# Three unrolled loops rolled up, and record loads one step nearer to their use

## The chip, the cores and the metric

The kernel runs on one core of one Trainium2 chip. The metric is the device time of an execution in microseconds, lower being better; it is given as the median of several runs. A profile of one execution shows what each engine did: TensorE (PE, with its weight loads as PEld), VectorE (DVE), ScalarE (ACT), GpSimd (POOL) and SyncE (SP), which here only starts transfers. A name with a q behind it (SPq, ACTq, DVEq) is the engine's sequencer, which handles waits, register operations, branches and the starting of transfers.

## What is computed

Four layers work on x of 4 x 512 x 64 x 64, each added to its input after a group norm. The essence of the reference:

```python
def step(carry, inp):                       # layer 0, 256 chunks of 16 tokens, in order
    W1c, b1c = carry
    xq, xk, xv, et = inp
    Z1 = xk @ W1c + b1c
    grad = _ln_l2_bwd(Z1, xv - xk, g, bb)
    Attn1 = jnp.tril(xq @ xk.swapaxes(-1, -2))
    b1_bar = b1c - jnp.tril(et) @ grad
    Z1_bar = xq @ W1c - et * Attn1 @ grad + b1_bar
    W1n = W1c - (last_eta * xk).swapaxes(-1, -2) @ grad
    b1n = b1c - (last_eta * grad).sum(-2, keepdims=True)
    return ((W1n, b1n), xq + _ln(Z1_bar, g, bb, EPS_IN))
# layers 1 and 3: y = irfft2(mlp(rfft2(x)) * rfft2(x)), the mlp complex, two layers, 4 groups of 128 channels
# layer 2: x * s, s a gate per channel from box means of x
x = x + L0(gn(x)); x = x + L1(gn(x)); x = x + L2(gn(x)); x = x + L3(gn(x))
```

## The kernel before

The kernel is a sequence of stages in float32. `opening` folds weights. `project` makes q, k, v and the learning rates of all tokens and writes *records* (k, v, rate) and queries to device memory. `scan_and_read` carries out the recurrence of layer 0 and, some steps behind it, reads its result, applies the output projection and writes x1. `fourier_forth` transforms x1, mixes in the spectrum and keeps the spectra; small stages turn layer 2 into factors per channel; `fourier_back` does layer 3 and the inverse transform.

Each engine has its own program, and all order between engines is by semaphores. A `Signal` counts events; `sig.at(step, n)` is the count to be waited for at event n of a step, an affine function of the step.

*The scan.* 256 steps (`at.s`), one per chunk of 16 tokens, eight to a `Place.p`, sixteen to a `Place.v`. A step handles four images in two groups of two (g = 0, 1). For each group TensorE computes z (`project_k`, L2281 and L2288), ScalarE squares and takes roots (L1969, L1972), VectorE computes the gradient in a chain of small operations (L2139 to L2165), TensorE updates the state (`update`, L2300), and ScalarE copies it out (L1962). GpSimd makes the bias sums and the gradients to be stored (L1892 to L1911). A record is 392 KB, in a ring of four buffers; `turn_keys` (L2271) transposes the keys of the *next* step's record and is a record's first use. It stands in an even step between `update` of group 1 and z of group 1, in an odd step behind `update` of group 0. The reading of a tile of 128 tokens of one image is spread over the steps: in odd steps the query is turned and keys are multiplied with queries, in even steps bias, state and weighted gradients are added (L2311 to L2330); the output projection (L2369) fills both.

SyncE's program for a step is, in this order: wait for both groups' updates (L1847), start a record load (L1812), then an image load and an output store (odd steps) or a query load (even steps), then for each group wait for its gradients and store them (L1857), and in even steps two loads of a tile's gradients (L1870). A wait in this queue holds up all transfers behind it.

*The transforms.* Each handles 16 units, one image and 128 channels. TensorE transposes, multiplies with the transform's matrix (L536 and L542 forth, L922 and L930 back) and mixes channels; ScalarE empties the transposes, VectorE the products. In the forward transform VectorE also does 32 box sums a unit (`box_of_last`, L410), whose results go to `amps[:, u]`.

*Loops.* In `project` each engine runs a hardware loop over the first three images (`eng.Fori`, L1291), and the fourth is written out. The scan and both transforms are written out completely: their `loop` is a Python loop, so every count and address is a constant of the program.

Of the kernel before, what the change touches and what calls it, by code (L numbers as in the profile page):

```python
# [14 lines left out]
B, C, H, W = 4, 512, 64, 64  # L15
# [112 lines left out]
def fourier_forth(nc, name, x_in, s_out, weights, biases, d, coef, chan_stats, block_sums):  # L128
# [18 lines left out]
    with ExitStack() as ctx:  # L147
# [70 lines left out]
        def loop(body):  # L218
            for u in range(UNITS):
                body(u, u // 2, u % 2, u % CT, u == UNITS - 1)  # L220
# [10 lines left out]
        def _(sp):  # L231
# [13 lines left out]
            def unit(u, k, rows, following):  # L245
                if rows:
                    sp.wait_ge(turned_ps.sem, turned_ps.at(u, PRE))
                    load(u + 2, k)
                if following:
                    store(u - 1, 1 - k, col_sb.at(u, SYM + 1))  # L250
# [7 lines left out]
            for u in range(UNITS):  # L258
                unit(u, u % 2, u + 2 < UNITS, u > 0)
# [5 lines left out]
        def _(pool):  # L265
# [38 lines left out]
            loop(unit)  # L304

        @block.scalar
        def _(act):
# [73 lines left out]
            loop(unit)  # L381
# [14 lines left out]
        def _(dve):  # L396
# [89 lines left out]
            loop(unit)  # L486
# [45 lines left out]
        def _(pe):  # L532
# [101 lines left out]
            loop(unit)  # L634
# [7 lines left out]
def fourier_back(nc, name, s_in, x_out, weights, biases, d, coef):  # L642
# [8 lines left out]
    with ExitStack() as ctx:  # L651
# [59 lines left out]
        def loop(body):  # L711
            for u in range(UNITS):
                body(u, u // 2, u % 2, u % CT, u == 0)
# [10 lines left out]
        def _(sp):  # L724
# [28 lines left out]
            for u in range(UNITS):  # L753
                unit(u, u % 2, u > 0, u + 2 < UNITS)
# [5 lines left out]
        def _(pool):  # L760
# [40 lines left out]
            loop(unit)  # L801

        @block.scalar
        def _(act):
# [52 lines left out]
            for u in range(UNITS):  # L857
                unit(u, u // 2, u % 2, u % CT, u == 0, u == UNITS - 1)
# [4 lines left out]
        def _(dve):  # L863
# [49 lines left out]
            loop(unit)  # L913
# [4 lines left out]
        def _(pe):  # L918
# [82 lines left out]
            loop(unit)  # L1001
# [600 lines left out]
def scan_and_read(nc, T, d, x_in, rec, q_in, grad, x_out, chan_stats):  # L1602
# [15 lines left out]
    with ExitStack() as ctx:  # L1618
# [176 lines left out]
        def loop(eng, body):  # L1795

            for v in range(SC // 2 + 1):
                for p in range(2):
                    for c in range(8):
                        body(Place(v, p, c), v < SC // 2)  # L1800
# [9 lines left out]
        def _(sp):  # L1810
# [26 lines left out]
            for s in range(3):  # L1837
                load_record(s, s)
# [3 lines left out]
            def body(at, scan):  # L1842
                s, c, v, p = at.s, at.c, at.v, at.p
                if scan:

                    for g in range(GR):
                        sp.wait_ge(state_ps[g].sem, state_ps[g].at(s, 0))  # L1847
                    load_record((c + 3) % RING, s + 3)
# [25 lines left out]
            for r in range(RING):  # L1874
                sp.wait_ge(rec_in[r].sem, rec_in[r].at(SC * 2 + (r < 3), 0))
# [827 lines left out]
```

## Time and profile before

| | |
|---|---|
| median of three runs | 5496.87 us (5495.77 to 5500.2) |
| the profiled execution | 5496.87 us |
| its span, first to last instruction | 5494.8 us |
| busy in the span | PE 5182.9, PEld 3981.5, DVE 4161.1, ACT 2608.8, POOL 2700.2 us |
| mean granted clock of TensorE | 0.978 |
| instructions | 134571 |
| stages, about | opening and projection to 1557 us, scan to 3797, forward transform 3830 to 4640, backward 4710 to 5495 |

Busy shares are averages over the span; a stage has to be looked at by itself. Matmuls are pipelined, and their ends are modelled, so what counts on PE are its gaps.

### The profile page before, as it was taken

Reading aid. Unit: us, or ns where it says so; the run is one execution under the profiler, and the core shown is the slowest. Engines: PE = TensorE matmul, PEld = TensorE weight load, DVE = VectorE, ACT = ScalarE, POOL = GpSimd, SP = SyncE. Lnnn points to the kernel's source line nnn. Section 1 sums busy time; section 2 is a strip of 40 time slices with the busy share of each in tenths; the row PEclk is TensorE's granted clock in tenths of the full one; section 3 lists DMA queues with packets and bytes.
Section 4 is the critical chain, followed back from the end, with each engine's and each line's share of the span. In section 5 each row is a group of like instructions: output and inputs, shape, how many; then the busy total and the mean of one; then the engine's idle time right before and its main releaser. Section 6 shows DMA issues by size and latency. Waiting matters only on the chain. (4 is left out here: it accounts for less than half of the span.)

```text
span 5494.8 us, 134571 instructions
## 1 busy us (share of the span) xinstructions
PE 5182.9 (94%) x44534; PEld 3981.5 (72%) x44534; DVE 4161.1 (76%) x14714; ACT 2608.8 (47%) x7573; POOL 2700.2 (49%) x4382
## 2 busy tenths in 40 slices
PE   5999999999969999999999999997999997799998
PEld 2444444444438888888888888886899986699998
DVE  4766667656558888888888888885888888566665
ACT  0111111111136777777777777773555554454454
POOL 1444444444436666666666666662454443333332
PEclk8999999999969999999999999998999999899999
DMA  4434444433324444444444444443122211221221
GB/s 185 167 121 156 152 139 152 136 124 126 128 88 121 129 127 126 127 127 130 127 127 127 128 127 128 126 128 132 75 94 79 94 79 49 90 94 78 86 87 78
DMA packets 599449, 644.80 MB, mean 117 GB/s; under 512 B 172980, under 2 KB 503100, under 8 KB 587868
## 3 DMA queue, kind: packets, MB, share of 16 engines
q1 hardware_dynamic: 440844, 491.84, 27.7%
q10 hardware_dynamic: 157904, 144.22, 7.8%
q8 instruction: 366, 6.00, 0.5%
q14 instruction: 335, 2.74, 0.2%
HBM read 357.96 MB, written 278.00 MB: 116 GB/s over the span
## 5 line engine op out<-in xcount | busy, mean ns | idle before, releaser
L1592 PE MATMUL proj_ps<-proj_w_sb,proj_h 128*128 128x512 f32 x3072 | 1345.2, 596 | 0.0
L1592 PEld LDWEIGHTS proj_ps<-proj_w_sb,proj_h 128*128 128x128 f32 x3072 | 576.6, 190 | 741.3 <-issue 722.4
L1495 DVE SCALAR_TENSOR_TENSOR proj_lin<-proj_ps,proj_rstd,proj_wbias_sb 128x512 f32<-128x512 f32 x384 | 283.4, 746 | 493.9 <-PE proj_ps L1592 488.3
L1900 POOL TENSOR_TENSOR scan_b_step<-scan_core,scan_rate_last 128x128 f32<-128x128 f32 x512 | 327.6, 640 | 595.0 <-DVE scan_core L2160 595.0
L2369 PE MATMUL scan_ps_y<-scan_o_t,proj_wo_sb 128*128 128x128 f32 x4096 | 566.2, 281 | 2.1 <-ACT scan_o_t L2003 2.1
L2369 PEld LDWEIGHTS scan_ps_y<-scan_o_t,proj_wo_sb 128*128 128x128 f32 x4096 | 496.7, 191 | 32.3 <-ACT scan_o_t L2003 2.6
L1410 POOL TENSOR_TENSOR proj_gk<-proj_rec,proj_gain_sb 128x256 f32<-128x256 f32 x256 | 181.2, 728 | 528.4 <-DVE proj_rec L1516 528.4
L1969 ACT ACTIVATE scan_square<-scan_ps_z 128x64 f32<-128x64 f32 x1024 | 219.1, 219 | 461.1 <-PE scan_ps_z L2288 457.4
L1404 POOL TENSOR_TENSOR proj_by_cos<-proj_lin,proj_rope 128x512 f32<-128x512 f32 x256 | 335.7, 1325 | 162.7 <-DVE proj_lin L1495 121.0
L2300 PE MATMUL scan_ps_w<-scan_step,scan_record 64*128 64x128 f32 x4088 | 354.2, 293 | 13.3 <-DVE scan_step L2165 12.3
L1962 ACT COPY scan_state_w<-scan_ps_w 128x512 f32<-128x512 f32 x480 | 278.7, 581 | 123.3 <-PE scan_ps_w L2300 122.2
L1908 POOL TENSOR_TENSOR scan_b_sum<-scan_b_step,scan_b_sum 128x128 f32<-128x128 f32 x512 | 317.5, 620 | 40.2
L2300 PEld LDWEIGHTS scan_ps_w<-scan_step,scan_record 64*128 64x128 f32 x4088 | 274.6, 190 | 44.2 <-DVE scan_step L2165 18.2
L280 POOL TENSOR_TENSOR fourier_spec<-fourier_prod 128x256 f32<-128x256 f32 (+1 forms) x144 | 130.5, 906 | 355.8 <-DVE fourier_prod L431 355.8
L410 DVE SCALAR_TENSOR_TENSOR fourier_boxes<-fourier_spec,fourier_tab 128x256 f32<-128x256 f32 (+3 forms) x544 | 302.5, 597 | 0.0
L542 PE MATMUL fourier_psD<-fourier_mats,fourier_turned 128*128 128x128 f32 x2148 | 291.9, 278 | 9.5 <-DVE fourier_spec L444 6.8
L782 POOL TENSOR_TENSOR fourier_spec<-fourier_prod 128x256 f32<-128x256 f32 (+1 forms) x144 | 98.1, 681 | 398.2 <-DVE fourier_prod L889 398.2
L542 PEld LDWEIGHTS fourier_psD<-fourier_mats,fourier_turned 128*128 128x128 f32 x2148 | 272.5, 192 | 22.1 <-DVE fourier_spec L444 9.9
L930 PE MATMUL fourier_psD<-fourier_mats,fourier_turned 128*128 128x128 f32 x2080 | 277.6, 277 | 4.1 <-ACT fourier_turned L808 4.1
L930 PEld LDWEIGHTS fourier_psD<-fourier_mats,fourier_turned 128*128 128x128 f32 x2080 | 262.1, 191 | 14.2 <-ACT fourier_turned L808 8.1
L2165 DVE TENSOR_TENSOR scan_step<-scan_core,scan_rate_last 128x256 f32<-128x256 f32 x512 | 219.2, 428 | 70.1 <-DVE scan_core L2160 3.6
L808 ACT COPY fourier_turned<-fourier_psT 128x512 f32<-128x512 f32 (+1 forms) x272 | 153.4, 565 | 242.3 <-PE fourier_psT L922 242.3
(326 smaller groups left out, 13189.2 us busy)
## 6 DMA issues: line engine op xcount, KB each, us to landing
scan_record<-records SPq DMA_DIRECT2D x259, 392.0 KB
records<-proj_rec ACTq DMA_DIRECT2D x256, 392.0 KB, 3.8
spectra<-fourier_spec SPq DMA_DIRECT2D x16, 2112.0 KB, 6.4
fourier_spec<-spectra SPq DMA_DIRECT2D x16, 2112.0 KB, 8.5
proj_h<-x SPq DMA_DIRECT2D x32, 1024.0 KB, 6.4
queries<-proj_q ACTq DMA_DIRECT2D x128, 256.0 KB, 3.8
gradients<-scan_stored SPq DMA_DIRECT2D x512, 64.0 KB
scan_q_in<-queries SPq DMA_DIRECT2D x128, 256.0 KB, 7.8
```

The source lines that it names most:

```text
L410: v.scalar_tensor_tensor(boxes[:, g % 2, 0:nj * 2 * nf].rearrange("p (j e f) -> p j e f", j=nj, e=2), spec[q][:, s, :, f], 1.0, tab[:, j, ...
L542: done = pe.matmul(psD[t % 2][:, col:col + P], turned[t % 2][:, j * P:(j + 1) * P], mat, start=True, stop=True)
L930: done = pe.matmul(psD[q][:, col:col + P], turned[q][:, j * P:(j + 1) * P], mat, start=n == 0, stop=n == len(terms) - 1)
L1404: g_.tensor_tensor(by_cos[q][:, n].rearrange("p (a e) -> p a e", e=32), lin[q][:, n].rearrange("p (a e) -> p a e", e=32), cos, ALU.mult).t ...
L1495: v.scalar_tensor_tensor(lin[q][:, n], ps[q][n][:], rstd[k][:, j:j + 1], T.wbias[:, n], ALU.mult, ALU.add).then_inc(lin_sb.sem, 1)
L1592: last = pe.matmul(ps[j % 2][n][:], h[k][:, ct, j * P:(j + 1) * P], T.w[:, n, ct], start=ct == 0, stop=ct == CT - 1)
L1900: v.tensor_tensor(b_step[g][:], core[g][:], rate_last[g][:, :, 2:3].broadcast_to([P, PB, HD]), ALU.mult).then_inc(b_step_sb[g].sem, 1)
L1908: v.tensor_tensor(b_sum[g][(c + 1) % RING][:], b_step[g][:], b_sum[g][c % RING][:], ALU.add).then_inc(b_sum_sb[g].sem, 1)
L1962: a.copy(state_of(g, at)[:].rearrange("p r b a e -> p r (b a e)"), ps_w[:, :, g].rearrange("p r b a e -> p r (b a e)")).then_inc(state_sb[ ...
L2165: v.tensor_tensor(step[g][:], core[g][:].unsqueeze(2).broadcast_to([P, PB, 2, HD]), rate_last[g][:, :, 0:2].unsqueeze(3).broadcast_to([P, ...
L2300: done = pe.matmul(ps_w[:, r, g, b].rearrange("p a e -> p (a e)"), record[at.ring][rows, PB * g + b, 0:2 * HD], step[g][rows, b].rearrange ...
L2369: pe.matmul(ps_y[:, n], T.wo[:, ct, n * P:(n + 1) * P], o_t[:, ct], start=ct == 0, stop=False)
```

## The change

The three Python loops become hardware loops with a few iterations left outside them. In the scan the first 16 steps and the last 16 (with the 16 in which only reading goes on) stay written out, and 224 steps are 7 iterations of 32. In the forward transform units 0 to 11 are 3 iterations of an image's four units, and the last four are written out (for SyncE the first four as well); in the backward one the first four are written out, units 4 to 15 are 3 iterations (2 for ScalarE and SyncE). Counts and addresses that depend on the iteration then come from registers. Besides, SyncE's record loads are moved: two instead of three are started ahead of the loop, and step s starts the load of record s + 2 instead of s + 3, once the updates of step s - 2 instead of s - 1 are done. The ring keeps its four buffers.

```diff
@@ fourier_forth
-        def loop(body):
-            for u in range(UNITS):
-                body(u, u // 2, u % 2, u % CT, u == UNITS - 1)
+        def loop(eng, body):
+            with eng.Fori(0, B - 1) as b:
+                for ct in range(CT):
+                    body(b * CT + ct, b * 2 + ct // 2, ct % 2, ct, False)
+            for ct in range(CT):
+                body((B - 1) * CT + ct, (B - 1) * 2 + ct // 2, ct % 2, ct, ct == CT - 1)
...
-            for u in range(UNITS):
-                unit(u, u % 2, u + 2 < UNITS, u > 0)
+            for n in range(CT):
+                unit(n, n % 2, True, n > 0)
+            with sp.Fori(1, B - 1) as b:
+                for n in range(CT):
+                    unit(b * CT + n, n % 2, True, True)
+            for n in range(CT):
+                unit((B - 1) * CT + n, n % 2, n < 2, True)
@@ fourier_back
-        def loop(body):
-            for u in range(UNITS):
-                body(u, u // 2, u % 2, u % CT, u == 0)
+        def image(b, body, first=False):
+            for ct in range(CT):
+                body(b * CT + ct, b * 2 + ct // 2, ct % 2, ct, first and ct == 0)
+
+        def loop(eng, body):
+            image(0, body, True)
+            with eng.Fori(1, B) as b:
+                image(b, body)
...
-            for u in range(UNITS):
-                unit(u, u // 2, u % 2, u % CT, u == 0, u == UNITS - 1)
+            image(0, unit, True)
+            with act.Fori(1, B - 1) as b:
+                image(b, unit)
+            for ct in range(CT):
+                unit((B - 1) * CT + ct, (B - 1) * 2 + ct // 2, ct % 2, ct, False, ct == CT - 1)
@@ scan_and_read
-            for v in range(SC // 2 + 1):
+            for p in range(2):
+                for c in range(8):
+                    body(Place(0, p, c), True)
+            with eng.Fori(0, (SC // 2 - 2) // 2) as v:
+                for p in range(4):
+                    for c in range(8):
+                        body(Place(v * 2 + (p // 2 + 1), p % 2, c), True)
+            for v in (SC // 2 - 1, SC // 2):
...
-            for s in range(3):
+            for s in range(2):
                 load_record(s, s)
...
                     for g in range(GR):
-                        sp.wait_ge(state_ps[g].sem, state_ps[g].at(s, 0))
-                    load_record((c + 3) % RING, s + 3)
+                        sp.wait_ge(state_ps[g].sem, state_ps[g].at(s, -1))
+                    load_record((c + 2) % RING, s + 2)
```

## Rows read from the trace of the kernel before

**Rows 1.** The page: TensorE's busy time, and its costliest group, the projection's.

```profile
PE 5182.9 (94%) x44534; PEld 3981.5 (72%) x44534; DVE 4161.1 (76%) x14714; ACT 2608.8 (47%) x7573; POOL 2700.2 (49%) x4382
...
L1592 PE MATMUL proj_ps<-proj_w_sb,proj_h 128*128 128x512 f32 x3072 | 1345.2, 596 | 0.0
```

**Rows 2.** Windows: length, busy PE, PEld, DVE, ACT, POOL, clock, DMA share, GB/s.

```profile
1700.00:3700.00 2000.00, 1969.27 (x27853) 1739.65 (x27852) 1782.02 (x8970) 1424.67 (x4993) 1264.24 (x2597) 1.00 0.44 127
3860.00:4600.00 740.00, 721.27 (x4840) 668.86 (x4839) 627.94 (x1784) 426.70 (x980) 360.80 (x429) 1.00 0.20 79
4750.00:5480.00 730.00, 717.20 (x4865) 672.22 (x4863) 469.50 (x933) 357.35 (x745) 258.30 (x369) 1.00 0.21 84
```

**Rows 3.** All waits of PE from 1700 to 3700: total us, times, longest.

```profile
PE scan_ps_turn L2340 <- ACT scan_k_t L1977: 22.2, 118, 0.2
PE scan_ps_z L2288 <- ACT scan_k_t L1977: 7.8, 30, 0.3
```

**Rows 4.** Timeline of SyncE in the scan: start, length, the transfer it starts.

```profile
2605.87 0.59 SPq L1812 DMA_DIRECT2D scan_record<-records  x1
...
2613.07 0.59 SPq L1812 DMA_DIRECT2D scan_record<-records  x1
...
2622.82 0.59 SPq L1812 DMA_DIRECT2D scan_record<-records  x1
...
2639.73 0.59 SPq L1812 DMA_DIRECT2D scan_record<-records  x1
```

**Rows 5.** Timeline of PE in the same stretch: the turns of keys.

```profile
2613.34 0.60 PE L2271 MATMUL scan_ps_turn<-proj_ident_sb,scan_record 128*128 128x128 f32 x4
...
2626.01 0.66 PE L2271 MATMUL scan_ps_turn<-proj_ident_sb,scan_record 128*128 128x128 f32 x4
...
2630.16 0.60 PE L2271 MATMUL scan_ps_turn<-proj_ident_sb,scan_record 128*128 128x128 f32 x4
```

**Rows 6.** DMA issues, 2380 to 2500: size, us to landing; then L1829 over the span.

```profile
scan_record<-records SPq DMA_DIRECT2D x14, 392.0 KB
...
scan_x_in<-x SPq DMA_DIRECT2D x7, 256.0 KB, 8.0
...
DMA to landing us min/median/max: 2.7/8.2/10.1
```

**Rows 7.** Timeline of DVE: the first operation of group 0 in two odd steps.

```profile
2604.05 0.29 DVE L2139 TENSOR_TENSOR scan_zg<-scan_ps_z,scan_gain 128x128 f32<-128x128 f32 x1 [0.74 <-ACT scan_square L1969]
...
2620.87 0.29 DVE L2139 TENSOR_TENSOR scan_zg<-scan_ps_z,scan_gain 128x128 f32<-128x128 f32 x1 [0.24 <-ACT scan_square L1969]
```

**Rows 8.** Lines of the projection's loop, 473 to 834: register operations, ns min/median/max.

```profile
L1304 SPq FUSED_REGOPS  x8: 37/37/43, 516.8 to 833.6; - x8
L1304 SPq MOVE proj_h<-x x8: 29/29/37, 516.9 to 833.7; - x8
...
L1484 DVEq ALU_OP  x24: 40/40/40, 499.2 to 831.5; - x24
```

**Rows 9.** Windows at the scan's beginning, columns as in rows 2.

```profile
1660.00:1663.00 3.00, 1.20 (x28) 0.60 (x26) 2.76 (x12) 1.85 (x7) 2.13 (x5) 0.98 0.27 81
1663.00:1666.30 3.30, 3.18 (x36) 2.46 (x36) 3.27 (x16) 1.47 (x3) 2.71 (x6) 0.50 0.26 93
```

**Rows 10.** Line L1291, the projection's loop: whole span, then its first return.

```profile
L1291 PEldq COMPARE_BRANCH  x3: 83/4977/4990, 458.1 to 1180.5; - x3
...
L1291 DVEq COMPARE_BRANCH  x1: 69/69/69, 471.7 to 471.7; - x1
...
L1291 ACTq COMPARE_BRANCH  x1: 67/67/67, 474.6 to 474.6; - x1
L1291 DVEq FUSED_REGOPS  x1: 74/74/74, 474.6 to 474.6; - x1
L1291 ACTq FUSED_REGOPS  x1: 65/65/65, 480.5 to 480.5; - x1
```

**Rows 11.** Groups of DVE in the forward transform, the costliest.

```profile
L410 DVE SCALAR_TENSOR_TENSOR fourier_boxes<-fourier_spec,fourier_tab 128x256 f32<-128x256 f32 (+2 forms) x475 | 269.1, 606 | 0.0
```

More of the change, by code:

```diff
@@ L303, in _ @@
                 nc.gpsimd.tensor_tensor(wneg[:, ct, 0], wneg[:, ct, 0], wt[:, ct, 1], ALU.subtract).then_inc(combined.sem, 1)
-            loop(unit)
+            loop(pool, unit)
         @block.scalar
@@ L380, in _ @@
                 evacuate(0, n - PRE)
-            loop(unit)
+            loop(act, unit)
             evacuate(UNITS - 1, ROW, 2 * P)
@@ L485, in _ @@
             dve.wait_ge(tab_in.sem, tab_in.at(0, 16))
-            loop(unit)
+            loop(dve, unit)
             dve.wait_ge(dft_ps.sem, dft_ps.at(UNITS - 1, PRE + ROW + 1))
@@ L633, in _ @@
             pe.wait_ge(combined.sem, combined.at(0, 2 * CT))
-            loop(unit)
+            loop(pe, unit)
             pe.wait_ge(prod_sb.sem, prod_sb.at(UNITS, 0))
@@ L752, in _ @@
                 load_weights(ct)
-            for u in range(UNITS):
-                unit(u, u % 2, u > 0, u + 2 < UNITS)
+            for n in range(CT):
+                unit(n, n % 2, n > 0, True)
+            with sp.Fori(1, B - 1) as b:
+                for n in range(CT):
+                    unit(b * CT + n, n % 2, True, True)
+            for n in range(CT):
+                unit((B - 1) * CT + n, n % 2, True, n < 2)
             store(UNITS - 1, 1)
@@ L800, in _ @@
             combine_weights(0)
-            loop(unit)
+            loop(pool, unit)
         @block.scalar
@@ L856, in _ @@
                 scale(0, 0, 0, n)
-            for u in range(UNITS):
-                unit(u, u // 2, u % 2, u % CT, u == 0, u == UNITS - 1)
+            image(0, unit, True)
[3 more added lines that the diff above has]
+                unit((B - 1) * CT + ct, (B - 1) * 2 + ct // 2, ct % 2, ct, False, ct == CT - 1)
             for t in range(NB1):
@@ L912, in unit @@
                                   ).then_inc(dft_sb.sem, 1)
-            loop(unit)
+            loop(dve, unit)
             for n in range(NB1):
@@ L1000, in _ @@
             pe.wait_ge(const_in.sem, const_in.at(0, 32))
-            loop(unit)
+            loop(pe, unit)
             pe.wait_ge(dft_sb.sem, dft_sb.at(UNITS, -NB1))
@@ L1874, in _ @@
             for r in range(RING):
-                sp.wait_ge(rec_in[r].sem, rec_in[r].at(SC * 2 + (r < 3), 0))
+                sp.wait_ge(rec_in[r].sem, rec_in[r].at(SC * 2 + (r < 2), 0))
             for g in range(GR):
```

## The prediction

> **What bounds the kernel now.** The page comes first: TensorE (PE) is busy 94% of the span [rows 1]. Busy shares are averages, so I cut the span by stage: the scan from 1700 to 3700 us, the forward transform from 3860 to 4600, the backward one from 4750 to 5480. PE is busy 98%, 97% and 98% of these, at the full granted clock [rows 2]. The waits say where the scan's 30.7 idle microseconds lie: 22.2 before the transposes of outputs, 0.19 each, and on no DMA [rows 3]. VectorE (DVE) is second, with 1782 of 2000 us busy in the scan. So nearly every microsecond that PE stands still will be added to the end, and in the scan DVE has about a tenth to spare.
>
> The scan's two-step rhythm has to be seen in the timelines. Even steps (bias, state and weighted products) and odd steps (query turn, key products) alternate. SyncE starts a record load in an odd step at 2605.87, 2622.82 and 2639.73 us: 16.93 us for a pair of steps [rows 4]. TensorE turns keys, the first use of a record, at 2613.34 and 2630.16 in even steps and at 2626.01 in the odd one between [rows 5].
>
> **The change, part by part.**
>
> *Record loads one step nearer to their use.* In the old kernel the load issued at 2605.87 is two loads further on than the turn at 2613.34; that turn's own record was asked for over 17 us ahead (as 2630.16 against 2613.07). In the new one the load of step s fetches record s+2, so the load of 2605.87 is the record of the turn at 2613.34: 7.4 us of lead (7.34 to 7.47). The other parity keeps 2626.01 - 2613.07 = 12.9 us. The trace gives no landing for the record load (392 KB); the nearest, 256 KB on the same queue, lands after 8.0 us in this stretch and 8.2 over the whole, with 2.7 and 10.1 as ends [rows 6]. I take 8.2: below the lead would be free, and the larger size may mean more. So PE, which works in order, waits at every second turn, before both products of z. The dropped wait for the second group's update (L1847) gives back almost nothing: the load already follows its neighbour in the queue within 0.1 us [rows 4].
>
> How long is the new ring? From the odd step's first DVE operation (2604.05) to the odd record issue after the next even step (2622.82) are 18.77 us, along DVE (which works without a gap through it), GpSimd and SyncE [rows 4, 7]. Then 8.2 to land. From the turn (2613.34) to the first DVE operation of the following odd step (2620.87) are 7.53. Together 34.50 us, and that spans two pairs: 17.25 a pair against 16.93, +0.32. It would be +0.8 if the wait were simply added; it isn't, as a longer pair also gives a longer lead. The unrolled ends have 16 such pairs: +5 us.
>
> *Register work in the rolled scan.* 224 of 256 steps (112 pairs) now run in the loop. The projection stage is a loop of the same kind already. There a DMA with an address from a register is preceded by a FUSED_REGOPS and a MOVE of 37 and 29 ns (0.07 together; 0.2 from the first's start to the DMA's; I take 0.14), and a wait's value costs an ALU_OP of 40 ns on DVE where it isn't still at hand [rows 8]. Behind the second group's stored gradients lie four DMAs (a gradient store, two gradient loads, the record) and two waits: 4 x 0.14 + 0.1 = 0.7 us more in the ring; formerly they were free under a lead of 17 us. Of DVE's some 65 waits in the ring (counted in the code) I expect half to need an operation. One fits under a previous instruction such as zg's of 0.29 us [rows 7], two don't. I take 0.6 us in all (bounds: 0, and 65 x 0.1 = 6.5), and 0.2 for the other engines. Ring: 34.5 + 0.7 + 0.6 + 0.2 = 36.0, so 18.0 a pair: +1.07, times 112 = **+120 us**.
>
> *The clock.* A pair of 18.0 leaves PE 1.1 to 1.3 us idle in one piece. Where the scan begins, PE was busy only 1.2 of the 3 us from 1660, and the 3.3 us right behind had a granted clock of 0.50 (1.2 GHz instead of 2.4) [rows 9]. Such a stretch costs 1.7 us of PE's work, half of that per pair since the ring spans two. From nothing to 0.85 a pair; I take 0.25: **+28 us**.
>
> *Back-edges.* The loops take a branch back 6 times in the scan, 2 in the forward and 2 in the backward transform (ACT and SyncE once there). What one costs stands in the projection [rows 10]: PE's taken branch lasts 4.99 us (the one that falls through 0.08); DVE comes to its next instruction 2.9 us after it (471.7 to 474.6), ACT 5.9 (474.6 to 480.5). PE's cost nothing there, for its sequencer was ahead of long matmuls (1345.2 us for 3072, 0.44 each [rows 1]). That cover is gone here: a matmul takes 0.15 us [rows 5], and in the transforms PE lives on ACT, which runs an instruction every microsecond (745 in 730 us [rows 2]). The engines reload at about the same time, so the largest counts, not the sum: about 5 us, the ends being 0 (all under queued work) and 5.9. In the scan PE has slack by then; I take 6 x 4.5 = **+27**. In the transforms PE drops to half clock behind the gap: 4 x (5 + 1.7) = **+27**.
>
> The Trainium skill has another price. "Advanced Engine Details and Errata", Sequencer and Instruction Queues (Control Flow Timing), gives a compare-and-branch 108 ns; ten would be 1 us in place of 54, an estimate. The trace agrees for a branch that falls through (83 ns on PE) but not for the taken one. The same section says that the instruction cache holds two lines of 256 instructions, four times the size on TensorE, which fits bodies of thousands of instructions being fetched anew.
>
> *Register work in the transforms.* 12 units of each are in loops. DVE's L410 now takes its output address from a register, 32 a unit; up to 32 x 0.15 = 4.8 us, hidden under instructions of 606 ns [rows 11], and DVE is idle 15% there. Without that cover it would be 12 x 4.8 = 58 us. PE runs ahead of its waits. I take 0.4 us a unit for hand-overs: **+10**.
>
> Sum, against the profiled execution's 5496.87 us (span 5494.8 and 2.1 around it; also the median of the three runs): 5 + 120 + 28 + 27 + 27 + 10 = +217, **5714 us**.
>
> **The rivals.**
> *No wait for records:* the load lands within 7.4 us, or the looped steps' own slowing lengthens the lead enough. Then only the back-edges (54), the transforms (10) and a DVE-bound pair (16.93 + 0.2, 22 us) remain: 5583. For it: such loads land after 2.7 us at best [rows 6], and PE waits for no record now. Against: the record is half as large again.
> *Register work is worse:* an ALU_OP for most waits, each exposed by 0.1 us. With 83 DVE waits a pair (the code), half of them exposed, the ring grows to 39 or more and DVE alone needs 19.5 to 20 a pair: +290 to +340 in the scan, 5890. For it: DVE has only a tenth to spare, in chains of short instructions.
> *All is hidden:* back-edges at the fall-through price and queues deep enough, as in the projection; records in time. 5498 to 5505, no difference to be told. Against: PE idle of 30.7 us in 2000 leaves no place to hide.
> *Faster:* SyncE no longer waits for the second group's update at L1847, and the straight code's instruction fetches end. If that wait had been holding back SyncE's later transfers and through them PE, it would decide as soon as it exceeded the other terms; its whole price is at most the scan's idle PE time, 30.7 us: 5466. Against: PE waits for no DMA and no gradient there, but for ACT [rows 3].
>
> **How the numbers follow.** Forecast (5640 to 5820) 0.57; no wait for records (5540 to 5640) 0.21; worse register work (5820 to 6000) 0.14; hidden 0.05; faster 0.03. The range 5560 to 5860 leaves 2 in 10 out: the upper part of the register case, the two fast ones and the lower edge of the second. A measurement can tell about 0.2% (11 us) here. Slower by more 0.93, within 0.04 (part of the hidden case may reach beyond 0.2%), faster 0.03.
>
> **What would show it.** In the new profile PE should wait for the record's DMA at the key turn (L2271), some 1 us, in every second step, and a pair of steps should last near 18 us by SyncE's record issues. COMPARE_BRANCH on PE should show about 5 us 6 + 2 + 2 times, with gaps on PE right there, and granted clock below 1.00 behind them. If PE waits for no record, the first step is wrong; if DVE has no idle left and its ALU_OPs stand between short instructions, the third term is too small; if PE has no gap at the branches, the fetch term is wrong. The forecast fails most easily in the landing time, since 0.8 us decides whether there is a wait at all.

## The result and the profile after

The changed kernel takes 5641.42 us (median of 4 runs, 5626.67 to 5644.74) against 5497.39 of the kernel before (5495.77 to 5500.2), run beside it: a ratio of 1.0256, 95% interval 1.0238 to 1.0275. That is 144 us slower. The forecast was 217 us slower, 5714 us. The sign and the range held, the size was half as large again as it should have been. 5641 is the lower edge of the stretch that the forecast called its own (5640 to 5820), and the time doesn't get there for the reasons of the sum: three of its terms were too large, and the one for the straight ends was much too small.

The page of the kernel after (busy time and share of each engine, instructions), and the two queues that carry instructions (packets, MB, share):

```profile
PE 5236.2 (93%) x44534; PEld 4008.5 (71%) x44534; DVE 4165.7 (74%) x14714; ACT 2613.6 (46%) x7573; POOL 2684.5 (48%) x4382
...
q8 instruction: 390, 6.39, 0.5%
q14 instruction: 459, 3.76, 0.2%
```

The same two queues before:

```profile
q8 instruction: 366, 6.00, 0.5%
q14 instruction: 335, 2.74, 0.2%
```

The rolled program is shorter, and yet more packets bring instructions: branches back have them fetched again.

TensorE does the same 44534 products as in [rows 1], so the 146 us by which the span grew (5494.8 to 5640.3) are idle time and products at half clock. The windows say in which stages, with the columns of [rows 2]:

```profile
1700.00:3700.00 2000.00, 1908.50 (x26484) 1669.78 (x26484) 1698.32 (x8528) 1356.21 (x4739) 1185.82 (x2469) 0.99 0.43 122
3860.00:4600.00 740.00, 676.32 (x4682) 628.28 (x4681) 580.48 (x1610) 394.81 (x915) 322.32 (x383) 0.97 0.24 91
4750.00:5480.00 730.00, 644.37 (x4215) 595.30 (x4214) 457.14 (x1024) 331.73 (x691) 252.22 (x359) 0.95 0.22 85
```

TensorE's idle time in the 2000 us of the scan went from 30.7 us [rows 2] to 91.5. (The transforms now start some 120 us later, so their windows hold other parts of them than in [rows 2]; their loss is read from turns and spans below.) The waits of TensorE in the same 2000 us of the scan, which stand against [rows 3]:

```profile
PE scan_ps_turn L2299 <- DMA scan_record<-records: 52.7, 64, 2.8
PE scan_ps_z L2309 <- issue: 16.6, 6, 3.4
PE scan_ps_z L2316 <- ACT scan_k_t L2005: 7.4, 28, 0.3
PE scan_ps_z L2316 <- ACT scan_state_w L1990: 3.4, 2, 1.9
PE scan_ps_turn L2368 <- ACT scan_k_t L2005: 2.0, 3, 0.7
```

Two new ones are there: 64 waits for the record's DMA at the turn of keys (0.82 us each), and six of 2.8 us that the profile puts down to nothing ("issue"): they lie at the branches back. The 22.2 us before the transposes of outputs have shrunk to 2.0. That is not the record wait's doing: the same happens in every kernel in which TensorE itself runs a loop, also in those without a record wait (1.1 to 4.9 us), and in none in which it runs straight code (21.1 with record waits).

The timelines of SyncE, TensorE and VectorE in the scan, which answer to [rows 4, 5, 7]. Two turns that waited, the record issues they waited for, and the first VectorE operation of the odd step between:

```profile
2616.01 0.62 SPq L1840 DMA_DIRECT2D scan_record<-records  x1
...
2650.40 0.62 SPq L1840 DMA_DIRECT2D scan_record<-records  x1
```

```profile
2623.56 0.66 PE L2299 MATMUL scan_ps_turn<-proj_ident_sb,scan_record 128*128 128x128 f32 x4 [0.78 <-DMA scan_record<-records]
...
2658.66 0.66 PE L2299 MATMUL scan_ps_turn<-proj_ident_sb,scan_record 128*128 128x128 f32 x4 [0.85 <-DMA scan_record<-records]
```

```profile
2631.08 0.29 DVE L2167 TENSOR_TENSOR scan_zg<-scan_ps_z,scan_gain 128x128 f32<-128x128 f32 x1 [1.36 <-ACT scan_square L1997]
```

This is the predicted ring, closed once: turn 2623.56, VectorE 7.52 later, the record issue two pairs on 19.32 later, the waiting turn 8.26 after that. 35.10 us for two pairs, 17.55 a pair. There are 113 turns of this parity in the 2000 us, and 64 wait: as the ring spans two pairs, a turn that waited is mostly followed by one that doesn't.

The branches back of the scan (line L1821, whole span: count, ns min/median/max, first and last), then ScalarE's first one alone; they answer to [rows 10]:

```profile
L1821 PEldq COMPARE_BRANCH  x7: 83/4472/5202, 1993.9 to 3708.6; - x7
```

```profile
L1821 ACTq COMPARE_BRANCH  x1: 55/55/55, 1995.1 to 1995.1; - x1
L1821 ACTq FUSED_REGOPS  x1: 68/68/68, 2000.4 to 2000.4; - x1
```

TensorE's taken branches last 4.1 to 5.2 us in the scan, and ScalarE comes to its next instruction 5.3 us after its branch.

To split the loss, one view serves for every kernel: the loading of a record as weights for the turn of keys, four per step, 257 steps, with its first and last start. Before, it ran from 1578.4 to 3727.3. After:

```profile
L2299 PEld LDWEIGHTS scan_ps_turn<-proj_ident_sb,scan_record x1028: 137/142/231, 1582.6 to 3848.4; 128*128 128x128 f32 x172
```

So the scan grew from 2148.9 to 2265.8 us, +116.9; what lies behind it from 1767.5 (5494.8 - 3727.3) to 1791.9, +24.4; what lies ahead of it by 4.2. Inside the scan, the 17th turn (the end of the straight steps) and the 241st (the end of the loop) are at 1694.04 and 3591.61 before, and after at:

```profile
1714.60 0.66 PE L2299 MATMUL scan_ps_turn<-proj_ident_sb,scan_record 128*128 128x128 f32 x4
...
3709.00 0.66 PE L2299 MATMUL scan_ps_turn<-proj_ident_sb,scan_record 128*128 128x128 f32 x4
```

The first 16 steps grew by 16.4 us (115.6 to 132.0), the 224 steps in the loop by 96.8 (1897.6 to 1994.4), the last 16 by 3.7. From the starts of all turns in the trace, I take the 112 pairs of the loop apart: the seven that begin with the loop's entry or a branch last 21.82 us on the mean, the 105 others 17.54.

### The profile page after: what moved, and what is told of

Its sections match the earlier page's. It is cut to its first block and busy times, and to the rows that moved or that the text cites. A ratio compares the mean times of both kernels' runs of the same rounds, so it can differ in the third digit from the quotient of the medians.

```text
span 5640.3 us, 144710 instructions
## 1 busy us (share of the span) xinstructions
PE 5236.2 (93%) x44534; PEld 4008.5 (71%) x44534; DVE 4165.7 (74%) x14714; ACT 2613.6 (46%) x7573; POOL 2684.5 (48%) x4382
## 5 line engine op out<-in xcount | busy, mean ns | idle before, releaser
L550 PEld LDWEIGHTS fourier_psD<-fourier_mats,fourier_turned 128*128 128x128 f32 x2148 | 273.4, 193 | 23.0 <-ACT fourier_turned L319 14.8
L2167 DVE TENSOR_TENSOR scan_zg<-scan_ps_z,scan_gain 128x128 f32<-128x128 f32 x512 | 146.0, 285 | 187.1 <-ACT scan_square L1997 162.4
```

Of the source, the lines that this page charges most:

```text
L550: done = pe.matmul(psD[t % 2][:, col:col + P], turned[t % 2][:, j * P:(j + 1) * P], mat, start=True, stop=True)
```

## The experiments

Each was timed against the kernel before in the same set of runs; "cost" is the difference of the medians. "Scan" is the time from the first to the last of those weight loads, less the 2148.9 us of before.

### One part at a time

**Record loads alone.** All code straight, the kernel before with:

```diff
-            for s in range(3):
+            for s in range(2):
                 load_record(s, s)
...
-                        sp.wait_ge(state_ps[g].sem, state_ps[g].at(s, 0))
-                    load_record((c + 3) % RING, s + 3)
+                        sp.wait_ge(state_ps[g].sem, state_ps[g].at(s, -1))
+                    load_record((c + 2) % RING, s + 2)
```

> The kernel before, all straight code, with one edit: record loads are issued one step nearer to their use (two steps ahead instead of three). The prediction's ring (34.50 us for two pairs of steps, 17.25 a pair against 16.93) gives 128 x 0.32 = +41 us, 5538 us, with TensorE waiting for the record's DMA at every second key turn, some 0.3 to 0.6 us each. First rival, the wait is simply added (8.2 us to land less 7.4 of lead, 0.8 a pair): +102, 5600 us. Second rival, records land in time in straight code, and only the loop's own slowness made them late in the changed kernel: 5497 to 5505 us, no wait for the record's DMA at all.

Measured: 5574.82 us, cost 79, ratio 1.0142 (1.0125 to 1.0159). Between the ring's price (41) and that of a wait simply added (102). Its waits of TensorE from 1700 to 3700:

```profile
PE scan_ps_turn L2271 <- DMA scan_record<-records: 39.4, 57, 1.9
PE scan_ps_turn L2340 <- ACT scan_k_t L1977: 21.1, 113, 0.2
PE scan_ps_z L2288 <- ACT scan_k_t L1977: 7.5, 29, 0.3
```

and the window of the same stretch, with a granted clock of 1.00 on the mean in spite of them:

```profile
1700.00:3700.00 2000.00, 1930.62 (x27053) 1694.24 (x27053) 1728.77 (x8702) 1381.30 (x4841) 1226.67 (x2519) 1.00 0.43 123
```

The ring can be followed here without any register in it. SyncE, then TensorE:

```profile
2616.37 0.58 SPq L1812 DMA_DIRECT2D scan_record<-records  x1
...
2651.32 0.58 SPq L1812 DMA_DIRECT2D scan_record<-records  x1
```

```profile
2625.02 0.66 PE L2271 MATMUL scan_ps_turn<-proj_ident_sb,scan_record 128*128 128x128 f32 x4 [1.05 <-DMA scan_record<-records]
...
2659.64 0.55 PE L2271 MATMUL scan_ps_turn<-proj_ident_sb,scan_record 128*128 128x128 f32 x3 [0.30 <-DMA scan_record<-records]
```

VectorE's first operation of the odd step between is at 2632.60. From there to the issue are 18.72 us (predicted 18.77), from the turn to it 7.58 (predicted 7.53), but the two landings take 8.65 and 8.32 us, not 8.2 (from issue to turn, the mean of all 57 waiting turns is 8.6, from 7.6 to 9.9). 8.65 + 7.58 + 18.72 = 34.95, 17.48 a pair; over the 224 middle steps the mean is 17.44 (17th turn at 1711.82, 241st at 3665.40) against 16.94 before. So the ring is the predicted one, and the estimate of the landing from a smaller transfer was some 0.4 us short. That accounts for most of the gap between 0.32 and 0.50 a pair: 56 us instead of 36 over these 112 pairs. The waits are fewer and longer than expected: 57 of the 114 turns of that parity, 0.69 us each, not every one with 0.3 to 0.6.

The rest of the 79 lies where the prediction hadn't looked. The first 16 steps take 134.7 us instead of 115.6, +19. The window from 1580 to 1720 of before, and of this kernel (columns of [rows 2]):

```profile
1580.00:1720.00 140.00, 118.97 (x1638) 90.85 (x1634) 115.56 (x614) 86.90 (x319) 81.63 (x195) 0.80 0.34 102
```

```profile
1580.00:1720.00 140.00, 108.96 (x1378) 81.50 (x1378) 98.81 (x530) 72.56 (x268) 71.05 (x171) 0.70 0.29 86
```

TensorE gets 260 products less done. It waits for the record there as well, and this is the view of its waits from 1578 to 1716:

```profile
PE scan_ps_turn L2271 <- DMA scan_record<-records: 13.7, 6, 5.6
```

The first steps have no outputs to compute yet and are shorter (12.4 to 14.8 us for each of the first ten pairs of before), while a record takes as long to land; and the granted clock, 0.80 on the mean of this window before, is 0.70 here.

**The scan's loop alone**, records still three steps ahead, transforms straight (the hunk of the scan's loop function from the change, and nothing else):

```diff
-            for v in range(SC // 2 + 1):
+            for p in range(2):
+                for c in range(8):
+                    body(Place(0, p, c), True)
+            with eng.Fori(0, (SC // 2 - 2) // 2) as v:
...
```

> The kernel before with only the scan rolled (16 steps straight, 7 rounds of 32 steps, the rest straight); records still three steps ahead, transforms straight. In the changed kernel the scan was some 117 us longer. If the nearer record loads carry most of it (my theory: ring 0.32 to 0.5 a pair and the register work of 0.7 on SyncE counts only because the lead is short), this kernel loses only its 6 branches back, 6 x 3 to 5 us = 18 to 30, and little of register work (0 to 0.2 a pair, up to 22): 5515 to 5550 us, and TensorE never waits for a record. If instead register work slows VectorE and the others by itself (rival), the pair of steps grows by 0.5 us or more here too: 5580 us or more. If branches back cost nothing where queues are deep (rival): 5497 to 5505.

Measured: 5517.43 us, cost 21, ratio 1.0035 (1.0021 to 1.0049); scan +29.0. No wait for a record. A pair that begins with the loop's entry or a branch lasts 21.63 us on the mean of seven, the other 105 last 16.89, 0.05 less than in straight code. So register work costs nothing where the lead is long, and a branch costs 4.9 us against the same pair of other rounds (16.75). One of them, in the starts of the turns of odd steps, 16.75 us for a pair and then 22.35 for the pair with the branch, with the wait that the branch puts in:

```profile
1950.14 0.66 PE L2278 MATMUL scan_ps_turn<-proj_ident_sb,scan_record 128*128 128x128 f32 x4
...
1966.89 0.66 PE L2278 MATMUL scan_ps_turn<-proj_ident_sb,scan_record 128*128 128x128 f32 x4
...
1971.32 0.43 PE L2288 MATMUL scan_ps_z<-scan_b_sum,scan_heads 128*32 128x128 f32 x8 [2.66 <-issue]
...
1989.24 0.66 PE L2278 MATMUL scan_ps_turn<-proj_ident_sb,scan_record 128*128 128x128 f32 x4
```

**The transforms' loops alone**, scan and record loads as before:

```diff
-            for u in range(UNITS):
-                body(u, u // 2, u % 2, u % CT, u == UNITS - 1)
+            with eng.Fori(0, B - 1) as b:
+                for ct in range(CT):
+                    body(b * CT + ct, b * 2 + ct // 2, ct % 2, ct, False)
...
```

> The kernel before with only the two Fourier transforms' loops rolled (2 branches back in each on TensorE); the scan and its record loads as before. The prediction gave 4 x (5 + 1.7) = 27 for the branches and 10 for register work, +37: 5534 us. By TensorE's idle time behind the branches in the changed kernel (3.3 us each in the forward, 6.6 in the backward transform), with 1.7 for half clock behind each: 2 x 5.0 + 2 x 8.3 = +27, 5524 us, and no register work to be seen. Rival: the changed kernel's transforms were slower for what the scan left behind (throttle state), then 5497 to 5505.

Measured: 5531.59 us, cost 35, ratio 1.0066 (1.0049 to 1.0083). TensorE's waits behind the branches, forward (window 3800 to 4650) and backward (4700 to 5520):

```profile
PE fourier_psT L544 <- issue: 8.1, 2, 4.1
```

```profile
PE fourier_psA L980 <- issue: 13.3, 2, 6.7
```

21.4 us of idle time at four branches. The three parts add up: 79 + 21 + 35 = 135 against 144 for the whole, no further apart than their intervals allow.

**A body of 16 steps instead of 32**, so 14 rounds and 13 branches:

```diff
-            with eng.Fori(0, (SC // 2 - 2) // 2) as v:
-                for p in range(4):
+            with eng.Fori(1, SC // 2 - 1) as v:
+                for p in range(2):
                     for c in range(8):
-                        body(Place(v * 2 + (p // 2 + 1), p % 2, c), True)
+                        body(Place(v, p, c), True)
```

> As the kernel with only the scan rolled, but with a body of 16 steps in 14 rounds instead of 32 steps in 7: 13 branches back instead of 6 over the same 224 steps in registers. The difference to that kernel is the price of 7 branches back and of nothing else. At 3 to 5 us each: +21 to +35 us against it. Rival, the branch costs nothing and the rolled scan's time is register work: equal within 5 us. A third way: the shorter body fits the engines' instruction stores better, so that a branch back costs less than 1 us each: within 7 us or even faster than with 7 rounds.

Measured: 5553.19 us, cost 57, ratio 1.0103 (1.0086 to 1.012), 36 more than with 7 rounds; in the traces the scans differ by 21.6 (+50.6 against +29.0). Seven more branches cost 3.1 (traces) to 5.1 us (medians) each. A body half as long is fetched anew all the same: the queues q8 and q14 carry 380 and 430 packets of instructions with 7 rounds, 387 and 492 with 14. (The 16-step kernel's profiled execution was its fastest and the other's its slowest, hence the two figures.)

### What makes the records late, and what it takes to undo it

**Both loads in even steps.** The nearer record loads, but the odd step issues none; the even step issues two, ahead of its gradient transfers:

```diff
-                if scan:
+                if scan and not at.odd:
                     for g in range(GR):
-                        sp.wait_ge(state_ps[g].sem, state_ps[g].at(s, -1))
-                    load_record((c + 2) % RING, s + 2)
+                        sp.wait_ge(state_ps[g].sem, state_ps[g].at(s, 0))
+                    for n in (2, 3):
+                        load_record((c + n) % RING, s + n)
```

> As the kernel with the nearer record loads alone (straight code), but the odd step issues no record load: the even step issues the records two and three steps ahead, in front of its gradient stores and gradient loads. The even parity keeps its 12.9 us of lead; the odd one no longer stands behind the gradient transfers that wait for VectorE and GpSimd. If the loss of 79 us comes from the ring through SyncE's order (my theory), it is gone here: 5490 to 5505 us, no wait for a record. Rival: a lead of two steps is too short for either parity, or a landing is slowed by other transfers whoever issues it: at least a third of the loss stays, 5525 us or more, with waits of TensorE for the record's DMA.

Measured: 5495.73 us, ratio 1.0003 (0.9993 to 1.0012). The loss is gone to the last microsecond. Its waits of TensorE from 1700 to 3700 are those of [rows 3] within 0.2 us:

```profile
PE scan_ps_turn L2340 <- ACT scan_k_t L1977: 22.4, 119, 0.2
PE scan_ps_z L2288 <- ACT scan_k_t L1977: 8.0, 30, 0.3
```

Two steps of lead are enough for the even records (12.9 us). Only the odd step's load, which stood behind gradient transfers, was late. In this edit that load moves ahead of them and so back to three steps before its use; the two are one move here and weren't tried apart.

**The same edit in the changed kernel**, all loops rolled:

> The changed kernel (all loops rolled, records two steps ahead) with the same edit: even steps issue both record loads, odd steps none. If the short lead of one parity is the only way in which register work on SyncE and VectorE costs anything (my theory), what remains are the branches: 21 us of the rolled scan and 35 of the rolled transforms, measured alone, so 5497 + 56 = 5553 us. Rival: register work costs something by itself when everything is rolled (the changed kernel was 144 us slower, 9 more than the three parts alone, 79 + 21 + 35): 5562 us or more.

Measured: 5538.11 us, cost 43, ratio 1.0084 (1.0064 to 1.0104); scan +10.9. Better than expected by 15, and the reason is at the branches: a pair with one lasts 19.33 us, not 21.63. With the records in time nothing is left of register work: the pairs without a branch last 16.90 us, against 16.94 in straight code.

**Half the bytes.** The nearer record loads in straight code (cost 79), each load cut to half:

```diff
+                nb = B if s < 4 else B // 2
-                sp.dma_start(record[ring][:].rearrange("p b e -> p (b e)"), rec[:, bass.ds(s * CS, CS)]...
+                sp.dma_start(record[ring][:, 0:nb].rearrange("p b e -> p (b e)"), rec[:, bass.ds(s * CS, CS), :, 0:nb]...
```

> The kernel with the nearer record loads alone (straight code, 79 us slower than before), but from the fifth record on only the first half of each record is loaded (batch elements 0 and 1; the others keep old data, so the outputs are not the reference's): 196 KB instead of 392. In that kernel two waiting turns of keys stand 8.65 and 8.32 us behind the record's issue, where the lead without a wait is 7.4. If landing is mostly bytes (my theory), half the size lands in 4 to 6 us, within the lead: 5490 to 5505 us and no wait for the record. If it is mostly a fixed latency or what stands ahead of it in the queue (rival): 7.5 us or more, waits stay, 5515 us or more.

Measured: 5503.52 us, ratio 1.0012 (1.0002 to 1.0021). From 1700 to 3700 no wait for a record is left, though the lead of that parity is 7.5 us (6.9 at the shortest): 196 KB land within that, 392 KB took 8.6 on the mean. The 8 us that remain are in the first 16 steps (122.8 us instead of 115.6), where 3 waits of together 3.7 us are left. One is for a record still loaded whole; the two for halves start 5.4 and 5.6 us behind their issue, as expected of half the size. The Trainium skill ("DMA: Bandwidth & Descriptors", Anatomy of one DMA) fits a transfer on GpSimd's path as 2.0 us plus bytes at 436 GB/s; for 392 KB that would be 2.9 us, an estimate, and no wait at all. SyncE's queue, at a DMA share of 0.43, takes 7.6 to 9.9, and the measurement decides.

### What a branch back costs, and on which engine

**TensorE's loop alone, and its complement.** Each engine has its own instruction stream, so one can be rolled and the others left straight. The loop function gets an argument, and in the first kernel only TensorE, in the second all but TensorE, passes it as true:

```diff
+        def loop(eng, body, rolled=True):
+            if not rolled:
+                for v in range(SC // 2 + 1):
+                    for p in range(2):
+                        for c in range(8):
+                            body(Place(v, p, c), v < SC // 2)
+                return
```

> Records three steps ahead, transforms straight; in the scan TensorE alone runs the loop of 7 rounds, the other engines run straight code. A rolled scan on all engines lost 4.8 us at each of its 7 entries and branches (pairs of steps of 21.6 us instead of 16.8), 7 x 4.8 = 34, and won back 0.06 us a pair, 7: 28 in the trace. If each engine's gap counts for itself and the largest decides (ACT idle up to 7.4 us there, TensorE 2.6 for fetching): here 7 x 2.7 plus half clock of up to 1.7 each = 19 to 31, less up to 7: 5509 to 5521 us. Rival, the other engines' gaps decide and TensorE runs ahead of its branch: 5490 to 5503 us.

> The complement: in the scan VectorE, ScalarE, GpSimd and SyncE run the loop of 7 rounds, TensorE straight code. If ScalarE's gap of 6 to 7 us is what the others end up waiting for: nearly the whole price of the rolled scan stays, 7 x 3 to 4.8 = 21 to 34: 5515 to 5530 us. Rival, TensorE's own fetch is the price and the others' gaps fit under its queued products: 5490 to 5503 us. Third way, the gaps add instead of overlapping: the two kernels' losses together give more than the 21 to 28 us of the scan rolled on all engines.

Measured: TensorE alone 5513.46 us, cost 18, ratio 1.0035 (1.0024 to 1.0046), with 7.4 in the profiled execution and scan +8.6: a pair with a branch lasts 19.11 us, 2.3 more than straight. All but TensorE: 5568.94 us, cost 74, ratio 1.0124 (1.0104 to 1.0145), scan +49.7, 23.11 us. The rest of the 74 lies ahead of the scan, whose first turn comes 23 us later than before (1601.6); the code there is the same, and I have no explanation. That is more than the highest expectation. The two kernels together lose 92 us where all engines rolled at once lose 21, the sign that was named for the "third way"; but it doesn't show that gaps add, for then the whole would cost as much as its parts. With all engines rolled part of the loss falls away. The packets of instructions show who fetches anew: with TensorE alone rolled only q8 grows (380 and 335), with all but TensorE only q14 (366 and 431).

**ScalarE's loop alone:**

> In the scan ScalarE alone runs the loop of 7 rounds, all other engines straight code; a record load in every step, transforms straight. With all but TensorE rolled each branch cost 6.3 us and the kernel 74, of which 23 lay ahead of the scan, in code that is the same. If ScalarE's refetch alone is that price (my theory): 7 x 4.8 to 6.3 = 34 to 44 us in the scan, pairs of 16.81 between, 5529 to 5545 us; the 23 us ahead of the scan are a matter of that one kernel and don't come back. Rival, it takes the gaps of several engines together (VectorE, SyncE): under 20 us, below 5515.

Measured: 5552.4 us, cost 57, ratio 1.0103 (1.0086 to 1.012); scan +58.3; a pair with a branch lasts 25.35 us, 8.5 more than the straight pair. ScalarE's branch and its next instruction:

```profile
L1805 ACTq COMPARE_BRANCH  x1: 60/60/60, 1961.4 to 1961.4; - x1
L1805 ACTq FUSED_REGOPS  x1: 68/68/68, 1967.1 to 1967.1; - x1
```

So ScalarE's gap alone is enough for the price, as expected, but the price is above the expected bound, and not for the gap's length: 5.8 us on the mean here, 6.9 in the rolled scan. The clock differs. The 21 us from 0.4 us before ScalarE's first branch, in this kernel and in the one with the whole scan rolled:

```profile
1961.00:1982.00 21.00, 17.28 (x163) 14.96 (x162) 11.15 (x56) 7.82 (x29) 7.61 (x17) 0.66 0.33 96
```

```profile
1967.30:1988.30 21.00, 17.11 (x221) 14.67 (x221) 14.00 (x71) 10.42 (x38) 9.32 (x21) 0.92 0.36 98
```

TensorE is busy for about the same time and gets 58 products less done, at a granted clock of 0.66 against 0.92. The kernel with all but TensorE rolled shows both cases in one program. Its six pairs with a branch last 26.0, 20.2, 22.1, 22.1, 26.9 and 27.6 us, ScalarE's gaps there are all between 5.1 and 6.2, and the granted clock of the 21 us is 0.67, 1.00, 0.92, 0.92, 0.69 and 0.66. Its first two:

```profile
1993.50:2014.50 21.00, 17.41 (x166) 15.08 (x165) 11.17 (x57) 7.96 (x29) 7.71 (x17) 0.67 0.36 101
2273.90:2294.90 21.00, 17.65 (x246) 15.54 (x245) 15.64 (x83) 12.48 (x45) 10.69 (x23) 1.00 0.37 102
```

So how long the clock stays at its lower level (1.2 GHz instead of 2.4) is what makes one branch cost some 3 us and another 11. What decides that stays open: ahead of these two, TensorE had stood 3.05 and 2.59 us in one piece, waiting for ScalarE's copy of the state, but 3.4 at each of the two branches with a clock of 0.92. The 23 us ahead of the scan didn't come back.

**Is it the record's transfer that slows ScalarE's fetch?** The scan's loop alone, with both record loads in even steps:

> Only the scan rolled, transforms straight, and even steps issue both record loads, so that none has been issued in the 10 us before a branch back. In the rolled scan with a load in every step, a record load was issued 3.4 us before ScalarE's branch, ScalarE's next instruction came 6.1 to 7.7 us after it, and each branch cost 4.8 us; in the fully rolled kernel with both loads in even steps it came after 3.2 to 3.8 us and each cost 2.5. If the fetching of instructions is slowed by the record's transfer (my theory), this kernel shows 3.2 to 3.8 us and loses 7 x 2.5 less 7 for the loop's cheaper pairs = +11: 5500 to 5510 us against 5517 of the rolled scan. Rival, the cheaper branches came from something else in the fully rolled kernel, such as where its code lies: ScalarE's 6 to 7 us are back and it takes 5515 us or more.

Measured: 5507.14 us, cost 12, ratio 1.002 (1.0011 to 1.003); scan +16.8; a pair with a branch 19.98 us. ScalarE at the first branch of the loop, in the rolled scan with a load in every step and in this kernel:

```profile
L1800 ACTq COMPARE_BRANCH  x1: 60/60/60, 1967.7 to 1967.7; - x1
L1800 ACTq FUSED_REGOPS  x1: 73/73/73, 1975.0 to 1975.0; - x1
```

```profile
L1800 ACTq COMPARE_BRANCH  x1: 60/60/60, 1960.6 to 1960.6; - x1
L1800 ACTq FUSED_REGOPS  x1: 68/68/68, 1964.4 to 1964.4; - x1
```

7.3 us against 3.8 here; over the six branches 6.1 to 7.7 (mean 6.9) against 3.1 to 4.4 (mean 3.7).

**The last doubt**, order or bytes: the rolled scan with a load in every step, each of half the bytes (the edit of the half record above).

> The rolled scan alone, with a record load in every step three steps ahead, as it was 21 us slower than before; but from the fifth record on each load brings only batch elements 0 and 1, 196 KB instead of 392 (the others keep old data, so the outputs are not the reference's). The order and the number of SyncE's transfers stay. If the bytes of the record in flight slow ScalarE's fetch at the branch (my theory), its next instruction comes 3.5 to 5 us behind the branch instead of 6.1 to 7.7, and a branch costs 2.5 to 3.5 us instead of 4.8: 5503 to 5513 us. Rival, it is the place of SyncE's instructions and not the bytes that made the branches cheap when both loads stood in even steps: ScalarE's 6 to 7 us stay, and 5515 us or more.

Measured: 5509.69 us, cost 15, ratio 1.0027 (1.0017 to 1.0037); scan +19.5; 20.56 us for a pair with a branch. ScalarE's first:

```profile
L1800 ACTq COMPARE_BRANCH  x1: 60/60/60, 1958.8 to 1958.8; - x1
L1800 ACTq FUSED_REGOPS  x1: 68/68/68, 1964.2 to 1964.2; - x1
```

5.4 us; 4.1 to 5.6 over the six, mean 5.0. The same order and number of transfers with fewer bytes gives the middle, so bytes in flight count. How much is less sure than 6.9 against 5.0 makes it look: the kernel with 14 rounds has full loads at the same place, 3.3 us before the branch, and a mean of 5.7 (5.0 to 7.0 over 13 branches), and the three other kernels with ScalarE in a loop and a full load in every step have 5.7 to 5.8. Against these the bytes explain a third of the way down to 3.7, against 6.9 somewhat more than half. For the rest, when the transfers start relative to the branch may count, which wasn't separated further.

No version came out faster than the kernel before. The best that the runs point to, TensorE's cheaper pairs (0.05 us each, some 6 us over the loop) with few branches, would win less than can be told from no change.

## Why the prediction was right in sign and too high

Against the sum's terms, from the profiled executions (+145.5 us of span):

| term | predicted | measured | from |
|---|---|---|---|
| straight ends, 16 pairs | 5 | 20 | turns 1 to 17 and 241 to 257: 16.4 + 3.7 |
| loop, 112 pairs without the branches | 120 | 67 | (17.54 - 16.94) x 112 |
| clock behind record waits | 28 | 0 in the loop | in the row above |
| branches of the scan | 27 | 30 | 7 x (21.82 - 17.54) |
| transforms | 27 + 10 | 24 | behind the last turn |
| ahead of the scan | 0 | 4 | first turn |

- **The record's ring: right, the waits spread otherwise.** PE waits for the record at the key turn of even steps, 0.8 us each. It was to wait in every one; it waits at 64 of 113, mostly every other one. In straight code the ring closes by the predicted pieces within 0.05 us except the landing. Undone, the loss of straight code vanishes (5495.73). The sized piece that missed is the landing time, 8.2 taken from 256 KB transfers [rows 6] against 8.6 on the mean of straight-code waits; halving the bytes shows that size matters (5.4 and 5.6). Price: 0.50 a pair, not 0.32.
- **Register work in the rolled scan: wrong by far in size.** 0.75 us a pair was charged. The piece of the ring that holds SyncE's and VectorE's register work grew from 18.72 to 19.32 us, 0.6 in two pairs where 1.5 was charged (over all rings 18.75 to 19.45 in the median). The record landed faster than in straight code, after 8.0 us on the mean of the 64 waiting turns against 8.6, for a reason that the runs don't show, so that only 0.1 a pair was left (17.54 against 17.44). Without the short lead it costs nothing, as the rolled scan alone (16.89 a pair), the one with all but TensorE rolled (16.96) and the changed kernel with both loads in even steps (16.90) show against 16.94. VectorE's half of it, 0.6 us for two exposed operations in a count of 65 waits, was a guess on a count; [rows 7] shows VectorE idle for 0.24 to 0.74 us ahead of both first operations, where such work fits (the prediction took VectorE to work without a gap there).
- **The clock: right thing, wrong places.** In straight code with 57 waits for records the granted clock stayed at 1.00 from 1700 to 3700. The half clock stood behind branches, and at the scan's beginning, where the clock was low in part already, it was lower with the waits (0.70 against 0.80). The 28 us charged to the pairs were nothing, and the straight ends cost four times their 5.
- **Back-edges: right in size, by luck in part.** Some five microseconds each were read off [rows 10]; the scan's cost 4.3 above the pairs around them, with the entry into the loop, not counted in the prediction, as the seventh. But TensorE stands only 2.8 us at its branch; the rest is waits for ScalarE a few microseconds later and products at half clock, which the prediction had charged to the transforms alone. And "the largest counts, not the sum" is wrong: TensorE's alone cost 2.3, ScalarE's alone 8.5, all together 4.9, less than the largest.
- **Transforms: too high by half** (37 against 24; alone they cost 35, or 32 in the profiled executions, and the runs don't show why more than in the changed kernel). The waits behind the four branches are 2.5 and 4.1 us in the forward and 6.4 and 6.8 in the backward transform, where 5 was taken for each. That is 20 of the 24, so that some 4 to 5 at most are left for half clock and register work, put at 7 and 10.
- **The rivals.** "No wait for records" (5583) is out: there were 64 waits in the scan's 2000 us. "Register work is worse" (5890) went the wrong way altogether. "All is hidden" would have needed a record load issued before the gradient transfers and covered branches. "Faster" (5466) is out too: the record loads alone, which bring the freed wait of SyncE with them, cost 79 us.

## What to carry to other kernels

When a prefetch is brought nearer, look for the issue that stands last behind other work in its queue, and close the ring through it: here one of two parities had 12.9 us of lead and the other 7.4, and moving one issue ahead of the gradient transfers (and with it back to its old distance) was worth the whole 79 us. Size the landing by a transfer of the same bytes in the same stretch, since a few tenths decide. And price a rolled loop by its branches (here 2 to 9 us each, by what else is in flight, which engines are rolled and what TensorE's clock does behind the gap), not by its register operations, which fit under other work unless they stand in a ring without slack; cost the stretches of another rhythm, such as the pipeline's filling, by themselves.

## What the runs showed of the hardware beyond that

- The time from ScalarE's taken branch to its next instruction depended on the data transfers: means of 5.7 to 6.9 us in the five kernels with 392 KB records loaded every step, 5.0 with 196 KB, 3.4 and 3.7 when no record load had been issued shortly before. The Trainium skill ("Advanced Engine Details and Errata", Control Flow Timing) has a compare-and-branch at 108 ns; ScalarE's branch itself lasts 40 to 67 ns in these traces, and the cost is what comes behind it.
- Rolling one engine can cost more than rolling all: 57 us with ScalarE's scan in a loop and everything else straight, 21 with all five.
- TensorE's pairs of steps were 0.05 us shorter in a loop (16.75 for the commonest pair) than in straight code (16.81), in each kernel in which TensorE was rolled and in none in which it wasn't; the wait of 0.19 us before the transposes of outputs [rows 3] goes with it.
- One kernel (all but TensorE rolled) lost 23 us ahead of the scan, in code that it shares with the others. That stays open.
